# Moving bias rows out of TensorE in a gated cross-attention block with a feed-forward of experts

## The chip, the cores and the metric

One core of one Trainium2 chip runs the whole program. The metric is the time of one execution in microseconds (us); each number of the profile comes from one profiled execution.

## What is computed

The input x is 4096 rows of 256 numbers (16 sequences of 256). Two blocks are added to it, each behind a learned gate:

```
x = x + tanh(g_xattn) * xattn(ctx_1024, layernorm(x))
x = x + tanh(g_ffn)   * ffn(layernorm(x))
```

xattn makes a long convolution of a projected context, `dcwhz`, and then runs two feed-forward layers of the same form with it between them:

```
ffn_(x) = silu(norm(x) @ W1 + b1) @ W2 + b2 + x
xr = ffn_(x; 1)            # first pass
y  = ffn_(xr * dcwhz; 2)   # second pass
```

ffn is a mixture of 16 small experts per head, eight heads of 32 numbers: `h = x @ Wm + bm`, the logits are `h @ expert_emb`, every expert computes `gelu(h @ W1 + b1) @ W2 + b2`, and the best two by softmax weight are summed and multiplied by Wo. In this text b1b and b2b are the second layers' biases of the first and of the second pass, and bm is the heads' bias.

## The kernel before

The 4096 rows are worked in eight blocks of 512 (NB = 8), b = 0 to 7. Every engine has its program written out by hand, in program order; engines wait for one another by counting semaphores only. There are three stages.

The **first pass** (0 to about 190 us) is the loop `for s in range(1, NB + 1)`. Each round has layer2(s - 1), then layer1(s). From s = 4 on it also has the convolution, 32 chunks of it (`convs`), eight in each of the rounds 4 to 7. In round 7 the eight chunks come ahead of layer1. Each chunk c needs its taps: SP loads them with four DMAs (`load_T`, L334) into one of seven slots, after chunk c - 7 has been computed. After the taps SP loads the first two blocks of x for the second pass (`load_x(1, b)`, L322) in its round 7.

The **second pass** (about 190 to 345 us) is the loop `for s in range(NB)`. TensorE does layer2(8 + s - 1), the transposes of the third norm of block s - 2 (`third_turn`), layer1(8 + s), heads(s - 2), logits(s - 3) and the transposes of the gated block s + 1 (`gated_turn`). Around it:

- VectorE takes the statistics of block s + 1 (`gated_stats`, L850, L857, L863), GpSimd raises the variance to the power -1/2 (`power`, L1481), VectorE makes the shift from it (`norm_shift`, L876, 128x4 numbers), and ScalarE applies both (`normed`, L1350, four times 128x256). Then ScalarE copies the high half of a transpose (L1319), does eight Silu activations for layer1 (L1327, L1330) and two for the heads (L1344).
- GpSimd makes the low half of each layer1 tile (`layer1_lo`, L1487), and gates blocks 3 to 7 (`gate`, L1497).
- VectorE adds the gated block to x (`second_sum`, L1037), takes the sum of layer2 (`second_out`, L1043), makes the low half of the heads (`heads_lo`, L947), and ends a round with the logits less their maximum (L1054, L1057).
- SP loads x of block s + 1, and spreads the heads over partitions.

The **third stage** (about 345 to 845 us) runs the experts: 256 steps of `up` (L739), Gelu on ScalarE (L1460), `down` (L751), a weighting on VectorE (L1243) and a sum on GpSimd (L1554). heads(6) and heads(7) are done at its start.

A sum in PSUM begins with a bias in two places. Each `layer2` starts its two banks with a product of ones (ON) and a bias row (BR) over 33 partitions: partition 0 holds the high half of the bias, partition 32 the low half (L554, two products of 512 columns). Each `heads` starts each of its two banks in the same way (L636, one product of 512 columns each). Weights are kept 64 times as great (SC = 64).

Of the kernel before, what the change touches and what calls it, by code (L numbers as in the profile page):

```python
# [7 lines left out]
ALU = mybir.AluOpType  # L8
# [3 lines left out]
F16 = mybir.dt.float16  # L12
# [17 lines left out]
C_BP1, C_BP2, C_A, C_GX, C_GF, C_B2 = 16, 19, 21, 22, 23, 24  # L30
C_N = 40
# [86 lines left out]
def flamingo_kernel(nc, xd, ctxT, peT, wp1, wp2, win, w1a, w1b, w2a, w2b, wm, wo,  # L118
                    ew1, ew2, eb, cols, rows, ident, ramp, tvec, ones, out):
    with ExitStack() as ctx:  # L120
# [19 lines left out]
        BR = sb("BR", 768, F16)  # L140
# [12 lines left out]
        RVS = WK[0:33, 10240:11008]  # L153
# [123 lines left out]
        g_br, g_bo, g_xo, g_ac, g_cm = (sem("g_" + n) for n in ("br", "bo", "xo", "ac", "cm"))  # L277

# [39 lines left out]
        def sync_program(sp):  # L318
# [30 lines left out]
            sp.dma_start(RVS, rows[0:33, 768:1536]).then_inc(l_rv, 16)  # L349
# [23 lines left out]
            sp.dma_start(RB[:, :], rows[:, 1536:1792]).then_inc(l_bo, 16)  # L373
# [8 lines left out]
            for s in range(1, NB + 1):  # L382
# [9 lines left out]
                if s == NB - 1:  # L392
                    for b in range(2):
                        sp.wait_ge(v_nm, 8 - b)
                        load_x(1, b)
# [19 lines left out]
            for s in range(NB):  # L415
# [3 lines left out]
                if s >= 2:  # L419
                    spread_heads(s - 2)  # L420

# [43 lines left out]
        def tensor_program(pe):  # L465
# [83 lines left out]
            def layer2(j, w, halfway=None):  # L549

                o = [PB[:, 256 * t:256 * t + 256] for t in range(4)]
                bias = BR[0:33, 256 * (j // NB):256 * (j // NB) + 256].unsqueeze(1).broadcast_to([33, 2, 256])
                for h in range(2):
                    pe.matmul(PB[:, 512 * h:512 * h + 512].rearrange("p (t n) -> p t n", t=2), ON[0:33, 0:128], bias,  # L554
                              start=True, stop=False)
                for k in range(4):
# [3 lines left out]
                    for t in range(4):  # L560
                        for a, b in THREE:
                            m = pe.matmul(o[t], S[b][:, 512 * k + 128 * t:512 * k + 128 * t + 128],  # L562
                                          w[a][:, 1024 + 256 * k:1024 + 256 * k + 256],
                                          start=False, stop=(k == 3 and t % 2 == 1 and a + b == THREE[2]))
# [65 lines left out]
            def heads(b):  # L630
# [3 lines left out]
                for g in range(2):  # L634
                    bank = take_pt("head", b, g)
                    pe.matmul(bank, BR[0:33, 512 + 128 * g:640 + 128 * g], ON[0:33, :], start=True, stop=False)  # L636
                    for i, (k, (a, bb)) in enumerate((k, ab) for k in range(2) for ab in THREE):
                        m = pe.matmul(bank, WM[a][:, 256 * k + 128 * g:256 * k + 128 * g + 128], xt[bb][:, 512 * k:512 * k + 512],  # L638
                                      start=False, stop=(i == 5))
# [176 lines left out]
        def vector_program(ve):  # L816
# [108 lines left out]
            def heads_hi(b):  # L925
                ht = heads_of(b)
                for g in range(2):
                    ve.wait_ge(p_head, 2 * b + g + 1)
                    ve.tensor_scalar(ht["h"][:, 512 * g:512 * g + 512], pt("head", b, g), 1.0 / SC, None,
                                     ALU.mult).then_inc(v_hh, 1)  # L930
# [12 lines left out]
            def heads_lo(b):  # L943
                ht = heads_of(b)
                for g in range(2):
                    ve.wait_ge(*heads_high(b, g))
                    ve.scalar_tensor_tensor(out=ht["l"][:, 512 * g:512 * g + 512], in0=pt("head", b, g), scalar=1.0 / SC,  # L947
                                            in1=ht["h"][:, 512 * g:512 * g + 512], op0=ALU.mult,
# [85 lines left out]
            def second_sum(b):  # L1034
                xs = XS[b % 2]
                ve.wait_ge(l_x[1][b % 2], 16 * (b // 2 + 1))
# [75 lines left out]
            ve.wait_ge(l_cv, 16)  # L1112
# [526 lines left out]
```

## Time and profile before

| what | us |
|---|---|
| median of three executions | 841.16 |
| lowest and highest of them | 837.32, 841.23 |
| the profiled execution: its time | 846.9 |
| its span, first to last instruction | 845.1 |
| TensorE busy in it | 798.6 |
| ScalarE busy | 669.0 |
| VectorE busy | 526.3 |
| GpSimd busy | 497.8 |

Busy time is what instructions took, and matmuls overlap, so a busy TensorE need not be at its peak. The page also gives the chain of waits: the work that ended last, followed back. Of its span 82% lies on TensorE, 5% on ScalarE, 4% on VectorE, 3% on SP's queue, 3% on DMAs and 1% on GpSimd.

### The profile page before, as it was taken

To read this page: it belongs to the slowest core of one execution; us is meant where nothing else is said; L and a number is where in the kernel's file an instruction comes from. 1 tells how busy PE (TensorE), PEld (TensorE's weight loads), DVE (VectorE), ACT (ScalarE), POOL (GpSimd) and SP (SyncE) were. 2 spreads that over 40 slices of the span, in tenths; PEclk is the share of its full clock that TensorE was granted. 3 is DMA by queue.
4 is the path that set the end of the run, shared out by engine and by line. 5 is a ranking of instruction groups with operands and counts; after the bars stand their busy time and mean duration, and the time that the engine had idled before them with its cause. 6 is when DMAs were issued, how large, how long until landed. Compare 5 with 4: busy or idle time off the path is not lost.

```text
span 845.1 us, 23835 instructions
## 1 busy us (share of the span) xinstructions
PE 798.6 (94%) x9954; PEld 385.3 (46%) x9954; DVE 526.3 (62%) x983; ACT 669.0 (79%) x832; POOL 497.8 (59%) x390
## 2 busy tenths in 40 slices
PE   7999795979999998999899999999999999999997
PEld 2676463655655555433243443443434334433433
DVE  2898854547677685568366566565665665664444
ACT  3345572536577875769999999999999999999995
POOL 1175420207754433249578678778787787787674
PEclk9999896989999999999999999999999999999999
DMA  8890199891032222556455555545555545545551
GB/s 289 182 250 29 59 186 188 156 192 29 29 88 63 64 71 53 147 144 168 134 133 169 162 152 151 165 155 152 158 164 149 160 156 159 151 161 160 153 151 61
DMA packets 85027, 117.10 MB, mean 139 GB/s; under 512 B 13075, under 2 KB 65427, under 8 KB 84692
## 3 DMA queue, kind: packets, MB, share of 16 engines
q1 hardware_dynamic: 84920, 115.58, 52.8%
q8 instruction: 78, 1.28, 0.7%
q14 instruction: 29, 0.24, 0.1%
HBM read 101.32 MB, written 6.94 MB: 128 GB/s over the span
## 4 chain that ended last, share of the span: by engine, by line
PE 82%; ACT 5%; DVE 4%; SPq 3%; DMA 3%; issue 2%; POOL 1%; DVEq 0%; ACTq 0%
PE PB L751 25%; PE PA L739 17%; PE PT L739 8%; PE PB L562 8%; PE PA L545 7%; PE PT L638 2%; PE PB L761 2%; SPq L334 2%; PE PA L506 2%; PE PB L602 2%; PE PB L491 1%; DMA WK<-in_x 1%; PE PA L588 1%; PE PT L522 1%; DMA RA<-wpd 1%
## 5 line engine op out<-in xcount | busy, mean ns | idle before, releaser
L1554 POOL TENSOR_TENSOR WK<-WK 128x512 f32<-128x512 f32 x239 | 321.7, 1346 | 111.8 <-DVE WK L1243 101.6
L1460 ACT ACTIVATE WK<-PA 128x1024 f32<-128x1024 f32 x349 | 360.2, 1141 | 11.0 <-PE PA L739 10.4
L751 PE MATMUL PB<-WK,EW 128*32 128x512 f32 x2048 | 265.8, 594 | 0.4 <-DVE WK L1243 0.4
L739 PE MATMUL PA<-RA,EW 98*32 98x512 f16 x2792 | 201.5, 380 | 0.8 <-ACT WK L1460 0.8
L1460 ACT ACTIVATE WK<-PT 128x1024 f32<-128x1024 f32 x163 | 187.2, 1149 | 1.8 <-PE PT L739 1.4
L1487 POOL TENSOR_TENSOR WK<-WK 128x512 f16<-128x512 f32 x64 | 80.1, 1263 | 139.7 <-ACT WK L1330 137.7
L739 PEld LDWEIGHTS PA<-RA,EW 98*32 98x32 f16 x2792 | 67.6, 95 | 155.1 <-issue 80.0
L739 PE MATMUL PT<-RA,EW 98*32 98x512 f16 x1304 | 99.4, 381 | 4.5 <-ACT WK L1460 3.4
L751 PEld LDWEIGHTS PB<-WK,EW 128*32 128x32 f32 x2048 | 62.2, 111 | 53.1 <-DVE WK L1243 1.2
L1243 DVE SCALAR_TENSOR_TENSOR WK<-PB,CV,W2h 128x512 f32<-128x512 f32 x64 | 48.1, 751 | 50.1 <-PE PB L751 50.1
L1327 ACT ACTIVATE WK<-PA,CV 128x512 f16<-128x512 f32 x64 | 44.1, 689 | 44.3 <-PE PA L545 43.4
L1481 POOL TENSOR_TENSOR SM<-SM 128x4 f32<-128x4 f32 (+1 forms) x24 | 32.4, 1348 | 78.7 <-DVE SM L890 45.8
L1243 DVE SCALAR_TENSOR_TENSOR WK<-PB,CV,W2l 128x512 f32<-128x512 f32 x64 | 48.0, 751 | 45.7 <-PE PB L751 45.7
L1243 DVE SCALAR_TENSOR_TENSOR WK<-PB,CV,DC 128x512 f32<-128x512 f32 x64 | 47.9, 748 | 36.8 <-PE PB L751 36.3
L739 PEld LDWEIGHTS PT<-RA,EW 98*32 98x32 f16 x1304 | 32.1, 96 | 77.2 <-issue 36.4
L1243 DVE SCALAR_TENSOR_TENSOR WK<-PB,CV,W1h 128x512 f32<-128x512 f32 x64 | 47.7, 746 | 28.2 <-PE PB L751 28.2
L562 PE MATMUL PB<-W2h,WK 128*128 128x256 f16 x256 | 45.0, 282 | 0.2 <-POOL WK L1487 0.2
L562 PE MATMUL PB<-W1h,WK 128*128 128x256 f16 x256 | 44.1, 279 | 0.0
L1330 ACT ACTIVATE WK<-PA,CV 128x512 f32<-128x512 f32 x64 | 43.9, 686 | 0.0
L545 PE MATMUL PA<-WK,W1h 128*128 128x512 f16 x128 | 39.4, 391 | 0.0
L545 PE MATMUL PA<-WK,W2h 128*128 128x512 f16 x128 | 38.1, 379 | 0.0
L562 PE MATMUL PB<-W2l,WK 128*128 128x256 f16 x128 | 36.1, 282 | 0.0
(209 smaller groups left out, 1081.9 us busy)
## 6 DMA issues: line engine op xcount, KB each, us to landing
RA<-wpd SPq DMA_DIRECT2D x128, 134.1 KB, 5.8
W1h<-wtd SPq DMA_DIRECT2D x128, 128.0 KB, 2.7
DC<-wtd SPq DMA_DIRECT2D x128, 128.0 KB, 2.7
W2h<-wtd SPq DMA_DIRECT2D x128, 128.0 KB, 2.7
W2l<-wtd SPq DMA_DIRECT2D x128, 128.0 KB, 2.8
WK<-in_x SPq DMA_DIRECT2D x15, 512.0 KB, 3.9
RA<-DC SPq DMA_DIRECT2D x96, 64.0 KB, 2.0
out<-WK SPq DMA_DIRECT2D x16, 256.0 KB, 2.8
```

The source lines that it names most:

```text
L334: sp.dma_start(slot(c)[p0:p0 + K1, :, :, :].rearrange("p q i n -> p (q i) n"), src).then_inc(l_T[c % TR], 16)
L545: m = pe.matmul(pa, w[a][:, 512 * k + 128 * n:512 * k + 128 * n + 128], xt[b][:, 512 * k:512 * k + 512], start=(i == 0), stop=(i == 5))
L562: m = pe.matmul(o[t], S[b][:, 512 * k + 128 * t:512 * k + 128 * t + 128], w[a][:, 1024 + 256 * k:1024 + 256 * k + 256], start=False, stop= ...
L739: m = pe.matmul(pre(k)[32 * j:32 * j + 32, 512 * q:512 * q + 512], EW1[0:98, 128 * e + 32 * j:128 * e + 32 * j + 32], TS[0:98, h, 512 * b: ...
L751: m = pe.matmul(o[32 * q:32 * q + 32, :], EW2[:, 32 * e:32 * e + 32], hb[:, 512 * q:512 * q + 512], start=True, stop=True)
L1243: ve.scalar_tensor_tensor(out=dst, in0=po("down", n), scalar=col(C_B2 + e), in1=WB[n // 2 % 4][:, 512 * (n % 2):512 * (n % 2) + 512], op0= ...
L1327: ac.activation(S["h"][:, 512 * n:512 * n + 512], pa, ACT.Silu, scale=1.0 / SC, bias=col(bcol + n))
L1330: ac.activation(SF[n], pa, ACT.Silu, scale=1.0 / SC, bias=col(bcol + n)).then_inc(a_silu, 1)
L1460: ac.activation(HB[n % NH][:, 1024 * p:1024 * p + 1024], pre(k)[:, :], ACT.Gelu, scale=1.0 / SC).then_inc(a_gelu, 1)
L1481: po_.tensor_tensor(SM[:, o:o + n], SM[:, o:o + n], SM[:, 6:7].broadcast_to([128, n]), ALU.pow).then_inc(g_pow, 1)
L1487: po_.tensor_tensor(sl, SF[n], sh, ALU.subtract).then_inc(g_slo, 1)
L1554: po_.tensor_tensor(AC[g], AC[g], PR[m % 3], ALU.add).then_inc(g_ac, 1)
```

## The change

- The second pass's layer2 (j >= 8) has no bias product. Its first product starts the bank. The bias b2b, times tanh(g_xattn), is added to x instead: GpSimd adds a row to each block of x as it has been loaded (`biased_x`, a tensor_tensor of 128x1024 through the helper `add_row`), eight times, and `second_sum` on VectorE waits for that (g_xb) and no longer for the load.
- heads has no bias product. The bias bm, times 64, is a column per half (C_BM), added as the result leaves PSUM: by ScalarE (Identity with a bias where it was Copy with a scale) for the blocks 0 to 5, and by VectorE in heads_hi and heads_lo. The heads stay 64 times as great; the later scales become 1/64 of what they were, and the row of ones becomes 64.
- The first pass's bias products contract over all 128 partitions, where it was 33; the others of BR are zero.
- BR and its setup shrink from 768 to 256 columns. One small VectorE instruction on 128x2 numbers is added at the start.
- SP loads the first two blocks of x for the second pass one round earlier (in its round 6), and the row of bo late, after the last biased_x.

```diff
-        BR = sb("BR", 768, F16)
+        BR = sb("BR", 256, F16)
...
-            sp.dma_start(RVS, rows[0:33, 768:1536]).then_inc(l_rv, 16)
+            sp.dma_start(RVS, rows[0:33, 768:1024]).then_inc(l_rv, 16)
...
-            sp.dma_start(RB[:, :], rows[:, 1536:1792]).then_inc(l_bo, 16)
+            sp.dma_start(RB[:, :], rows[:, 1024:1280]).then_inc(l_bo, 16)
...
-                if s == NB - 1:
+                if s == NB - 2:
                     for b in range(2):
                         sp.wait_ge(v_nm, 8 - b)
                         load_x(1, b)
...
+            sp.wait_ge(g_xb, NB)
+            sp.dma_start(RB[:, :], rows[:, 1280:1536]).then_inc(l_bo, 16)
...
-                bias = BR[0:33, 256 * (j // NB):256 * (j // NB) + 256].unsqueeze(1).broadcast_to([33, 2, 256])
-                for h in range(2):
-                    pe.matmul(PB[:, 512 * h:512 * h + 512].rearrange("p (t n) -> p t n", t=2), ON[0:33, 0:128], bias,
+                bias = BR[:, :].unsqueeze(1).broadcast_to([128, 2, 256])
+                for h in range(2) if j < NB else ():
+                    pe.matmul(PB[:, 512 * h:512 * h + 512].rearrange("p (t n) -> p t n", t=2), ON[:, 0:128], bias,
                               start=True, stop=False)
...
-                    pe.matmul(bank, BR[0:33, 512 + 128 * g:640 + 128 * g], ON[0:33, :], start=True, stop=False)
                     for i, (k, (a, bb)) in enumerate((k, ab) for k in range(2) for ab in THREE):
                         m = pe.matmul(bank, WM[a][:, 256 * k + 128 * g:256 * k + 128 * g + 128], xt[bb][:, 512 * k:512 * k + 512],
-                                      start=False, stop=(i == 5))
+                                      start=(i == 0), stop=(i == 5))
...
-                    ve.tensor_scalar(ht["h"][:, 512 * g:512 * g + 512], pt("head", b, g), 1.0 / SC, None,
-                                     ALU.mult).then_inc(v_hh, 1)
+                    ve.tensor_scalar(ht["h"][:, 512 * g:512 * g + 512], pt("head", b, g), col(C_BM + g), None,
+                                     ALU.add).then_inc(v_hh, 1)
...
-                    ve.scalar_tensor_tensor(out=ht["l"][:, 512 * g:512 * g + 512], in0=pt("head", b, g), scalar=1.0 / SC,
-                                            in1=ht["h"][:, 512 * g:512 * g + 512], op0=ALU.mult,
+                    ve.scalar_tensor_tensor(out=ht["l"][:, 512 * g:512 * g + 512], in0=pt("head", b, g), scalar=col(C_BM + g),
+                                            in1=ht["h"][:, 512 * g:512 * g + 512], op0=ALU.add,
...
-                ve.wait_ge(l_x[1][b % 2], 16 * (b // 2 + 1))
+                ve.wait_ge(g_xb, b + 1)
...
-                    ac.activation(ht["h"][:, 512 * g:512 * g + 512], bank, ACT.Copy, scale=1.0 / SC).then_inc(a_hh, 1)
+                    ac.activation(ht["h"][:, 512 * g:512 * g + 512], bank, ACT.Identity, bias=col(C_BM + g)).then_inc(a_hh, 1)
...
-                ac.activation(HB[n % NH][:, 1024 * p:1024 * p + 1024], pre(k)[:, :], ACT.Gelu, scale=1.0 / SC).then_inc(a_gelu, 1)
+                ac.activation(HB[n % NH][:, 1024 * p:1024 * p + 1024], pre(k)[:, :], ACT.Gelu, scale=1.0 / (SC * SC)).then_inc(a_gelu, 1)
...
+            def biased_x(b):
+
+                po_.wait_ge(l_x[1][b % 2], 16 * (b // 2 + 1))
+                add_row(XS[b % 2]).then_inc(g_xb, 1)
...
+            po_.wait_ge(l_bo, 16)
+            po_.wait_ge(a_tanh, 1)
+            po_.tensor_scalar(RB[:, :], RB[:, :], GX, None, ALU.mult).then_inc(g_rb, 1)
+            po_.wait_ge(g_rb, 1)
+            biased_x(0)
+            biased_x(1)
             layer1_lo(7, range(1))
...
             for s in range(NB):
                 if 1 <= s < NB - 1:
                     power(norm2(s + 1))
+                if s >= 2:
+                    biased_x(s)
                 layer1_lo(8 + s, range(2))
...
-        ("ones", np.ones((2, 32768), np.float16))]
+        ("ones", np.full((2, 32768), SC, np.float16))]
```

**GpSimd, from the end of round 1 to the end of round 2 of the second pass.** WK is x in L1496 and the low halves elsewhere; XR is the gated block; RB is the bias row; L1481, L1487 and L1497 of before are L1486, L1492 and L1502 in the changed kernel. Before:

```order
L1497 TENSOR_TENSOR XR<-XR,DC 128x1024 [waits v_dc,v_out]
L1481 TENSOR_TENSOR SM<-SM 128x4 [waits v_ep]
L1487 TENSOR_TENSOR WK<-WK 128x512 [waits a_silu] x2
L1481 TENSOR_TENSOR SM<-SM 128x4 [waits v_ep]
L1487 TENSOR_TENSOR WK<-WK 128x512 [waits a_silu] x2
L1497 TENSOR_TENSOR XR<-XR,DC 128x1024 [waits v_dc,v_out]
```

and now:

```order
L1502 TENSOR_TENSOR XR<-XR,DC 128x1024 [waits v_dc,v_out]
L1486 TENSOR_TENSOR SM<-SM 128x4 [waits v_ep]
L1496 TENSOR_TENSOR WK<-WK,RB 128x1024 [waits l_x10]
L1492 TENSOR_TENSOR WK<-WK 128x512 [waits a_silu] x2
L1486 TENSOR_TENSOR SM<-SM 128x4 [waits v_ep]
L1492 TENSOR_TENSOR WK<-WK 128x512 [waits a_silu] x2
L1502 TENSOR_TENSOR XR<-XR,DC 128x1024 [waits v_dc,v_out]
```

The added row, L1496 on 128x1024, stands right behind the `power` of the next block and ahead of the first two low halves. It stands so in rounds 2 to 6; in round 7 there is no such `power` ahead of it, and blocks 0 and 1 are done ahead of the low halves of the first pass's last block.

**SP, at the last taps of the first pass.** RA<-wpd are taps, WK<-in_x are blocks of x; L334 and L322 are L335 and L323 in the changed kernel. Before:

```order
L334 DMA RA<-wpd 30x8x286 [waits p_conv]
L334 DMA RA<-wpd 30x8x286 x3
L334 DMA RA<-wpd 30x8x286 [waits p_conv]
L334 DMA RA<-wpd 30x8x286 x3
L322 DMA WK<-in_x 128x4x256 [waits v_nm] x2
L398 DMA RA<-in_ones 2x32768 [waits v_out,p_conv]
```

and now:

```order
L335 DMA RA<-wpd 30x8x286 [waits p_conv]
L335 DMA RA<-wpd 30x8x286 x3
L323 DMA WK<-in_x 128x4x256 [waits v_nm] x2
L335 DMA RA<-wpd 30x8x286 [waits p_conv]
L335 DMA RA<-wpd 30x8x286 x3
L399 DMA RA<-in_ones 2x32768 [waits v_out,p_conv]
```

The two loads of x have moved ahead of the taps of the last chunk, number 31.

## Rows read from the trace of the kernel before

**Rows 1.** The page: busy time of the engines, and what the DMAs moved in 40 slices.

```profile
PE 798.6 (94%) x9954; PEld 385.3 (46%) x9954; DVE 526.3 (62%) x983; ACT 669.0 (79%) x832; POOL 497.8 (59%) x390
GB/s 289 182 250 29 59 186 188 156 192 29 29 88 63 64 71 53 147 144 168 134 133 169 162 152 151 165 155 152 158 164 149 160 156 159 151 161 160 153 151 61
```

**Rows 2.** The chain of waits from 140 to 200: start, length, what.

```profile
175.44 0.43 SPq L334
...
179.68 7.75 DMA RA<-wpd
```

**Rows 3.** The chain of waits in the second pass, and just behind it.

```profile
231.18 1.57 ACT WK L1350 x3
...
260.78 0.59 PE PB L554 x2
...
279.11 0.59 PE PB L554 x2
...
346.26 1.40 PE PT L638 x6
```

**Rows 4.** Timeline, TensorE at both kinds of bias product: start, duration of the group.

```profile
196.99 0.38 PE L545 MATMUL PA<-WK,W1l 128*128 128x512 f16 x1
197.30 0.60 PE L554 MATMUL PB<-BR,ON 33*128 33x512 f16 x2
197.83 0.39 PE L562 MATMUL PB<-W1h,WK 128*128 128x256 f16 x2
...
234.66 0.39 PE L636 MATMUL PT<-ON,BR 33*128 33x512 f16 x1
234.97 0.60 PE L638 MATMUL PT<-WK,WMh 128*128 128x512 f16 x2
...
239.67 1.16 PE L522 MATMUL PT<-ID,WK 128*128 128x128 f32 x8 [1.51 <-DVE DC L947]
```

**Rows 5.** Timeline, GpSimd in the second pass.

```profile
202.21 4.68 POOL L1497 TENSOR_TENSOR XR<-XR,DC 128x1024 f32<-128x1024 f32 x2
...
224.67 2.26 POOL L1487 TENSOR_TENSOR WK<-WK 128x512 f16<-128x512 f32 x2
...
229.37 1.01 POOL L1481 TENSOR_TENSOR SM<-SM 128x4 f32<-128x4 f32 x1
234.93 2.31 POOL L1487 TENSOR_TENSOR WK<-WK 128x512 f16<-128x512 f32 x2 [4.55 <-ACT WK L1330]
```

**Rows 6.** Timeline, VectorE at the small shift that frees the next norm, and a gate.

```profile
203.21 1.38 DVE L876 SCALAR_TENSOR_TENSOR SM<-SM 128x4 f32<-128x4 f32 x1
...
224.73 1.11 DVE L876 SCALAR_TENSOR_TENSOR SM<-SM 128x4 f32<-128x4 f32 x1 [3.13 <-POOL SM L1481]
...
230.41 0.16 DVE L876 SCALAR_TENSOR_TENSOR SM<-SM 128x4 f32<-128x4 f32 x1 [1.12 <-POOL SM L1481]
...
260.55 1.28 DVE L835 TENSOR_TENSOR WK<-PT,WK 128x512 f16<-128x512 f32 x2
```

**Rows 7.** Timeline, ScalarE and VectorE in one round of the second pass.

```profile
265.14 2.08 ACT L1350 ACTIVATE WK<-XR,SM 128x256 f32<-128x256 f32 x4 [2.60 <-DVE SM L876]
...
273.39 0.68 ACT L1330 ACTIVATE WK<-PA,CV 128x512 f32<-128x512 f32 x1
...
264.88 0.16 DVE L876 SCALAR_TENSOR_TENSOR SM<-SM 128x4 f32<-128x4 f32 x1 [1.12 <-POOL SM L1481]
...
278.27 0.69 DVE L1057 TENSOR_TENSOR DC<-PB,SM 128x512 f32<-128x512 f32 x1
```

**Rows 8.** Line L322 from 178 to 184, the loads of x: durations ns, starts us, landing us.

```profile
L322 SPq DMA_DIRECT2D WK<-in_x x2: 633/1098/1562, 180.3 to 181.0; - x2
...
DMA to landing us min/median/max: 8.2/8.5/8.9
```

**Rows 9.** Windows at half clock: length, busy time of the engines, PEclk, DMA share, GB/s.

```profile
183.40:193.60 10.20, 8.37 (x84) 4.60 (x85) 4.30 (x7) 1.68 (x3) 0.00 (x0) 0.51 0.53 125
241.40:244.80 3.40, 3.40 (x18) 2.46 (x18) 2.72 (x11) 2.03 (x5) 3.01 (x3) 0.52 0.33 77
```

More of the change, by code:

```diff
@@ L29 @@
 C_G1, C_BE1, C_B1A, C_G2, C_BE2, C_B2A = 0, 2, 4, 8, 10, 12
-C_BP1, C_BP2, C_A, C_GX, C_GF, C_B2 = 16, 19, 21, 22, 23, 24
-C_N = 40
+C_BP1, C_BP2, C_A, C_GX, C_GF, C_B2, C_BM = 16, 19, 21, 22, 23, 24, 40
+C_N = 42
 R_BIN, R_GLN, R_BLN = range(3)
@@ L152, in flamingo_kernel @@
         RZ = W2["l"][:, 0:1536].bitcast(F32)
-        RVS = WK[0:33, 10240:11008]
+        RVS = WK[0:33, 10240:10496]
         G1S, G2S = ([SM[:, 8 + 2 * j + k:9 + 2 * j + k] for k in range(2)] for j in range(2))
@@ L277, in flamingo_kernel @@
         g_br, g_bo, g_xo, g_ac, g_cm = (sem("g_" + n) for n in ("br", "bo", "xo", "ac", "cm"))
+        g_rb, g_xb = sem("g_rb"), sem("g_xb")
         def pt_freed(kind, i, k):
@@ L563, in layer2 @@
                                           w[a][:, 1024 + 256 * k:1024 + 256 * k + 256],
-                                          start=False, stop=(k == 3 and t % 2 == 1 and a + b == THREE[2]))
+                                          start=(j >= NB and k == 0 and t % 2 == 0 and a + b == THREE[0]),
+                                          stop=(k == 3 and t % 2 == 1 and a + b == THREE[2]))
                 m.then_inc(p_l2, 1)
@@ L1112, in vector_program @@
             ve.wait_ge(l_cv, 16)
+            ve.tensor_scalar(CV[:, C_BM:C_BM + 2], CV[:, C_BM:C_BM + 2], SC, None, ALU.mult)
             ve.tensor_scalar(SM[:, 8:10], CV[:, C_G1:C_G1 + 2], SC, None, ALU.mult)
@@ L1365, in exp @@
                 ac.wait_ge(s_ts[b], 128)
-                ac.activation(weighed(b), ranked(b), ACT.Exp, scale=1.0 / SC).then_inc(a_exp, 1)
+                ac.activation(weighed(b), ranked(b), ACT.Exp, scale=1.0 / (SC * SC)).then_inc(a_exp, 1)
             ac.wait_ge(l_cv, 16)
@@ L1535, in pool_program @@
                 if n == 2:
-                    po_.wait_ge(l_bo, 16)
-                    po_.wait_ge(a_tanh, 1)
+                    po_.wait_ge(l_bo, 32)
                     po_.tensor_scalar(RB[:, :], RB[:, :], GF, None, ALU.mult).then_inc(g_bo, 1)
@@ L1606 @@
         byp(a[X + "b2a"]), byp(bp1), byp(a[X + "bp2"][tap]), one(a[X + "a"]),
-        one(a["g_xattn"]), one(a["g_ffn"]), np.tile(a[F + "b2"].T, (4, 1))], axis=1)
+        one(a["g_xattn"]), one(a["g_ffn"]), np.tile(a[F + "b2"].T, (4, 1)),
+        byp(a[F + "bm"])], axis=1)
     rows = np.broadcast_to(np.concatenate([
-        a[X + "b_in"], a[X + "g_ln"], a[X + "beta_ln"], a[X + "b1b"], a[X + "b2b"], a[F + "bm"],
-        a[F + "bo"]])[None, :], (128, 7 * 256)).copy()
+        a[X + "b_in"], a[X + "g_ln"], a[X + "beta_ln"], a[X + "b1b"], a[X + "b2b"],
+        a[F + "bo"]])[None, :], (128, 6 * 256)).copy()
     for i in range(3):
```

## The prediction

> **What bounds the kernel now.** I read the page first, then the chain of waits, then the timelines of single engines in the second pass, then the DMAs, then the clock. TensorE is busy for 798.6 of 845.1 us [rows 1], and 82% of the chain lies on it, so every product taken away looks like gain. The chain shows where that is not so. At the end of the first pass it leaves TensorE: SP issues taps back to back from 175.44, and the chunk that is last waits for a landing of 7.75 us that ends at 187.43 [rows 2]. In the rounds 0 to 2 of the second pass it runs over ScalarE, VectorE and GpSimd (one piece of ScalarE starts at 231.18 [rows 3]), while TensorE stands 1.51 us idle ahead of 239.67 [rows 4]. In the rounds 3 to 7 it is TensorE's again, with one short detour per round. The bias products of two such rounds start at 260.78 and 279.11, so a round takes 18.33 us [rows 3]. heads(6) at the start of the third stage is on the chain too (346.26) [rows 3]. Behind that, nothing of the third stage is changed but scales.
>
> **What TensorE saves.** Two bias products of layer2 take 0.60 us as a group, the second starting 0.216 behind the first (0.60 less the 0.38 of one product). The last full product starts at 196.99 and would be followed at 197.21; the bias starts at 197.30. It would be over at 197.73; the next starts at 197.83 [rows 4]. So besides 0.43 us of columns there are two gaps of 0.10, one at each change between 33 and 128 rows. A product of heads costs the same way 0.216 plus two gaps: from 234.66 to 234.97 it is 0.31 [rows 4], with the gap ahead 0.41. TensorE's work falls by 8 x 0.63 = 5.0 us for layer2 of the second pass, 16 x 0.41 = 6.6 for the heads, and 8 x 0.20 = 1.6 for the gaps in the first pass, where the columns stay. In all 13.2 us. The Trainium skill, page "TensorEngine Tiling (Array Packing)", Key Properties, says that a change of tiling mode drains the TensorEngine; by that rule the gaps are real and go, and the trace agrees with its 0.10 us at each. Without it the first pass would give nothing.
>
> **Where the saving lies on the path.**
> 1. First pass: the chain has the bias products of the rounds 1 to 4 and 6 on it, 5 x 0.20 = 1.0; later rounds hide it behind the taps. VectorE may take part of it, so I take **-0.6** (0 to -1.0).
> 2. Rounds 0 and 1 of the second pass: **0**. The other engines set the end (0 to -1.3, both layer2 biases).
> 3. Rounds 3 to 6, TensorE's by the chain: layer2 0.59 to 0.63 and two heads 0.82, so 1.41 each, a round of 16.92. What comes next is worked out below.
> 4. Behind the last waits: part of layer2(14) 0.3, heads(5) 0.8, part of layer2(15) 0.4, heads(6) and heads(7) 1.6. Together **-3.1** (-2.0 to -3.7).
>
> **What GpSimd gets.** Eight additions of 128x1024. The nearest row is the gate of the same size, 4.68 for two, so 2.35 each [rows 5]: 18.8 us in all. GpSimd has room: in round 2 its `power` ends at 230.38, and it then waits 4.55 us until 234.93 for ScalarE [rows 5]. Nor is x late, since it was loaded a round earlier. Counted as engine time the addition is hidden. But it is placed right behind `power`, at the moment when VectorE wants to make the small shift L876 from the same result. Alone the shift takes 0.16 us (230.41, 264.88) [rows 6, 7]. Where GpSimd went straight on with another large operation it took 1.11 us (224.73 to 225.84), just the time of the first of GpSimd's two low halves (2.26 for two, from 224.67) [rows 5, 6]. At 203.21 it took 1.38 and ended at 204.59, and the first of the two gates ended at 202.21 + 2.35 = 204.56 [rows 5, 6]. So VectorE waits until GpSimd's whole instruction is over. With 2.35 us in that place the shift is 2.3 us late in each of the rounds 2 to 6. The Trainium skill, page "GPSIMD Engine Reference", Key points, says that GpSimd shares its SBUF interfaces with VectorE and contends with instructions that have two SBUF inputs; the shift is one, and the rows agree.
>
> What waits for the shift: ScalarE's norm of the next block, and behind it in ScalarE's queue everything of the round; in VectorE's queue the routing, second_out and the rest.
> - Round 2: ScalarE is the chain from 231.18 [rows 3]. +2.3 less the 0.6 that TensorE saves at the end: **+1.7** (0 to +2.3).
> - Rounds 3 to 6. The loop without TensorE is: from VectorE's 260.55 to the shift at 264.88, 4.3 [rows 6, 7]; 0.3 to ScalarE; the norm 2.1, a transpose's high half 1.1, eight activations at not under 0.57 each (4.6), the heads 1.1; then VectorE up to the end of L1057 at 278.96, 2.0 from the heads. That is 15.4. With 2.3 for the wait it is 17.7, against 16.92 for TensorE and 18.33 now. In round 4 and 6 VectorE itself is full: it has four or five routing operations of 0.69, and I count 16.0 us of work in round 4, with 2.3 more again 18.3. In round 5 ScalarE has a table load and the exponentials. So the rounds come out at -0.6 to +0.7 each. I take **0** for all four (-2.4 to +2.8).
> - The heads' activation reads a bias column. No row has this form; between 0 and 0.1 each, as the Silu with a bias, 0.68 [rows 7], has over the 0.6 of a plain copy. **+0.3** (0 to +1.0).
>
> **What SP's order costs.** SP's queue is backed up at 175.44, so the two loads of x (512 KB each) will be issued at about 177.7, ahead of the last chunk's four tap loads. Before, they were issued at 180.3 and 181.0 and landed 8.2 to 8.9 us later, so at 189.2 to 189.9 [rows 8], while the taps were in at 187.43 [rows 2]. The bytes are the same and the queue is full, so whoever is last is in at about 189.4: **+2.0** on the chain. If the order in the queue did not count it would be 0. If both x had to pass whole at 289 GB/s [rows 1] it would be +3.6. The late load of bo and its wait on g_xb cost nothing: the eighth addition is done in round 7, long before the third stage needs SP. The smaller BR setup and the one VectorE instruction of some 0.16 us lie beside TensorE's first products: 0.
>
> **The clock.** From 183.4 to 193.6 and from 241.4 to 244.8 the granted clock is at half (1.2 GHz of 2.4) [rows 9]. Both follow idle time of TensorE, the second the 1.51 us ahead of 239.67 [rows 4]. The change makes both idle times longer by about 2 us. A stretch of 3.4 us at half costs 1.7. I count one more: **+1.7** (0 to +6.8, four).
>
> **Sum.** -0.6 + 0 - 3.1 + 1.7 + 0 + 0.3 + 2.0 + 1.7 = +2.0 us. Against the profiled execution's 846.9 us that is 848.9; that execution was 0.7% above the median of the three, 841.16, and I put the difference on the median: **843 us**. A measurement of this kernel can tell about 0.5% (4.2 us) from no change, so this is no change.
>
> **Rivals.**
> - A, the shift does not wait: either the shift wins the race with the addition (it starts 0.03 us after `power` ends, GpSimd's next one no later), or the addition leaves gaps for it. Then round 2 gives -0.6 and the rounds 3 to 6 give 4 x -1.41 = -5.6. The sum is -0.6 - 3.1 - 0.6 - 5.6 + 2.0 and half a stretch of clock, 0.9: -7.0, or 834 us. For it: only two rows show the wait, and with other sizes. Against: both end exactly with GpSimd's instruction. Chance 0.20.
> - B, slower, by the clock: the idle time at the end of the first pass and of round 2 costs four stretches at half clock where I count one: three more by 1.7 on top of +2.0 is +7.1, or 848 us. It decides from three stretches on (+5.4); with two it is +3.7, under 0.5%. For it: TensorE's work gets thinner and its waits longer in the same places. Against: in the rounds 3 to 6 idle times of about 1 us cost no stretch. Chance 0.12. The SP order at its upper bound with two stretches gives +5.3, also slower: 0.10.
> - C, the order of x and taps does not count: 0 for +2.0, and 841 us. Chance 0.15, of it 0.05 with a small gain over 0.5%.
> - D, the forecast: 0.43.
>
> Faster by over 0.5%: A and a part of C, 0.25. Slower: B's two, 0.22. The same: 0.53. The range takes in A nearly whole and B: 834 to 848.
>
> **What will show it.** Right: the shift takes about 2.4 us in five rounds; rounds 3 to 6 stay near 18.3 us though TensorE has longer gaps; no 33-row product is left and the first pass's two take 0.60 with no gap around them; the last chunk's products start near 189.5; heads(6) follows `up` at once. Wrong: a shift of 0.2 us with the addition beside it, rounds near 17 us (rival A), or a last tap landing at 187.5 (rival C).

## The result and the profile after

The changed kernel takes 847.9 us (median of 6 runs, 844.6 to 849.57) where the kernel before takes 839.24 (6 runs): ratio 1.0095, 95% interval 1.0065 to 1.0126, so **about 8 us slower**. Timed once more beside 17 runs of the kernel before, it came to 1.0080 (1.0045 to 1.0115). 847.9 lies inside the range of 834 to 848, at its very end, and is not the case that I held likeliest. All ratios here leave out the few runs that lay over 1.5% above the fastest of their kernel (two of `gaps_filled`, 1620 and 4449 us, one of `moved_both`, 2574 us, and three of the kernel before); the medians hold them, which moves them by 0.4 us at most.

The two profiles hide the difference: 845.1 us of span before, 844.4 after. The profiled execution of before was one of its longest. What it has too much stands in the first pass: the last chunk of the convolution is summed up at 190.55 us there, and at 181.9 to 187.4 in the profiles of six other kernels with the same order of loads.

The page of the changed kernel, busy time of the engines and the lines of slices:

```profile
span 844.4 us, 23786 instructions
...
PE 786.7 (93%) x9922; PEld 385.5 (46%) x9922; DVE 538.7 (64%) x984; ACT 667.3 (79%) x832; POOL 515.9 (61%) x399
...
PEclk9999897979999999899999999999999999999999
```

TensorE is busy for 11.9 us less than in [rows 1], GpSimd for 18.1 us more, which is the size that the diff lets one expect (13.2 and 18.8). GpSimd's number repeats (514.9 in the second profile of the changed kernel); TensorE's has to be read with care, since its busy time grows where its clock is low (32 convolution products take 0.63 us as a group at 177.59 and 1.05 at 186.63, at half clock): `first_pass_alone`, below, has nearly the products of the kernel before and is busy for 790.8 us, where the kernel before is for 798.6. The time is in what these averages hide.

**The shift.** VectorE's timeline of the changed kernel, its small shift (L879, L876 before) in the rounds 2 and 3 and what stands behind it, and then GpSimd's in the same place:

```profile
228.59 2.31 DVE L879 SCALAR_TENSOR_TENSOR SM<-SM 128x4 f32<-128x4 f32 x1 [1.12 <-POOL SM L1486]
230.82 1.27 DVE L1047 SCALAR_TENSOR_TENSOR XR<-PB,SM,WK 128x1024 f32<-128x1024 f32 x1
...
245.79 2.30 DVE L879 SCALAR_TENSOR_TENSOR SM<-SM 128x4 f32<-128x4 f32 x1 [1.12 <-POOL SM L1486]
```

```profile
227.55 1.01 POOL L1486 TENSOR_TENSOR SM<-SM 128x4 f32<-128x4 f32 x1
228.52 2.35 POOL L1496 TENSOR_TENSOR WK<-WK,RB 128x1024 f32<-128x1024 f32 x1
...
244.75 1.01 POOL L1486 TENSOR_TENSOR SM<-SM 128x4 f32<-128x4 f32 x1 [0.52 <-DVE SM L866]
245.72 2.35 POOL L1496 TENSOR_TENSOR WK<-WK,RB 128x1024 f32<-128x1024 f32 x1
```

Four elements per partition take 2.3 us, from 0.16 [rows 6, 7]. The shift starts 0.07 us behind the addition and ends with it (230.90 and 230.87), in all five rounds 2 to 6. From the shift of round 2 to that of round 3 it is 17.2 us (14.9 before), and from there to that of round 6 it is 57.3 us (56.2 before).

**The end of the first pass.** VectorE's last two sums of the convolution, first of the changed kernel, then of the kernel before:

```profile
188.76 0.69 DVE L1010 TENSOR_REDUCE DC<-PB 128x256 f32<-128x512 f32 x1 [5.23 <-PE PB L606]
189.62 0.69 DVE L1010 TENSOR_REDUCE DC<-PT 128x256 f32<-128x512 f32 x1 [0.16 <-PE PT L606]
```

```profile
189.70 0.69 DVE L1006 TENSOR_REDUCE DC<-PB 128x256 f32<-128x512 f32 x1 [2.40 <-PE PB L602]
190.55 0.69 DVE L1006 TENSOR_REDUCE DC<-PT 128x256 f32<-128x512 f32 x1 [0.16 <-PE PT L602]
```

The first of the two is of the last chunk but one. Its transposes stand behind the last chunk's products in TensorE's program, so it waits for the last taps too; the wait is 2.8 us longer (5.23 against 2.40 idle). TensorE's rows at the last chunk's products, changed and before, show what it waits for:

```profile
186.63 1.05 PE L592 MATMUL PA<-RA 60*32 60x256 f16 x32 [3.82 <-DMA RA<-wpd]
```

```profile
187.56 1.05 PE L588 MATMUL PA<-RA 60*32 60x256 f16 x32 [0.99 <-DMA RA<-wpd]
```

The loads of x now stand ahead of these taps.

**The clock.** Busy time and granted clock in 20 us windows of the second pass (columns: window, length, TensorE, its weight loads, VectorE, ScalarE, GpSimd, then PEclk, DMA share, GB/s); first the changed kernel, then the kernel before:

```profile
250.00:270.00 20.00, 18.20 (x137) 11.72 (x135) 16.88 (x34) 13.17 (x25) 9.88 (x7) 1.00 0.26 69
270.00:290.00 20.00, 17.95 (x127) 11.51 (x125) 17.82 (x37) 16.18 (x28) 9.87 (x7) 0.91 0.35 87
290.00:310.00 20.00, 17.48 (x125) 11.46 (x124) 16.94 (x33) 13.25 (x25) 10.10 (x8) 0.91 0.19 47
310.00:330.00 20.00, 18.42 (x138) 11.77 (x137) 16.31 (x35) 13.20 (x23) 11.45 (x8) 1.00 0.25 67
330.00:350.00 20.00, 16.96 (x138) 10.89 (x136) 8.08 (x18) 14.69 (x20) 3.56 (x4) 0.83 0.39 106
```

```profile
250.00:270.00 20.00, 18.93 (x137) 11.52 (x136) 15.05 (x36) 13.62 (x24) 7.45 (x6) 1.00 0.25 67
270.00:290.00 20.00, 18.93 (x137) 11.54 (x136) 15.27 (x41) 17.26 (x29) 8.28 (x7) 1.00 0.36 93
290.00:310.00 20.00, 18.93 (x137) 11.35 (x135) 15.82 (x37) 14.46 (x26) 9.68 (x9) 1.00 0.27 66
310.00:330.00 20.00, 18.92 (x137) 11.32 (x136) 13.00 (x25) 11.71 (x21) 8.30 (x7) 1.00 0.17 41
330.00:350.00 20.00, 17.11 (x150) 9.97 (x152) 7.96 (x18) 13.28 (x19) 3.41 (x4) 0.91 0.51 132
```

Before, TensorE was busy for 18.93 of 20 us in the rounds 3 to 6 and never lost its clock. Now it is busy for 17.5 to 18.4, and three stretches of 3.4 us at half clock (1.2 GHz) are new: at about 278.8, at 299.3, and one more behind 336.8. In all 17.5 us of the second pass are at half clock, where there were 9.9 (3.1 of these are the end of the stretch that begins in the first pass [rows 9]).

A table of all kernels for the next section. "Second pass" is the distance in the profile from the last sum of the convolution to VectorE's last `norm_eps` (norm3 of block 7); "at half" is how much of it had the half clock, and "net" is the pass less half of that, as if TensorE had worked at full clock and had been the bound throughout. "Granted" is the median over the runs of the mean clock; for the kernel before it was 0.976, 0.978, 0.981 and 0.980 beside the four groups of experiments.

| kernel | median us | ratio to before (95%) | granted | second pass | at half | net |
|---|---|---|---|---|---|---|
| before | 839.2 | 1 | 0.976-0.981 | 157.6 | 9.9 | 152.7 |
| changed | 847.9 | 1.0095 (1.0065-1.0126) | 0.965 | 160.2 | 17.5 | 151.4 |
| changed, again | 845.9 | 1.0080 (1.0045-1.0115) | 0.970 | 162.0 | 22.7 | 150.7 |
| x_loads_early | 844.2 | 1.0053 (1.0024-1.0083) | 0.974 | 158.4 | 12.6 | 152.1 |
| add_moved | 839.0 | 0.9979 (0.9956-1.0002) | 0.973 | 150.7 | 6.7 | 147.3 |
| add_in_four | 838.2 | 0.9976 (0.9949-1.0002) | 0.974 | 155.9 | 16.6 | 147.6 |
| sum_left_out | 837.4 | 0.9963 (0.9936-0.9990) | 0.972 | 153.0 | 12.1 | 146.9 |
| gaps_filled | 841.6 | 1.0020 (0.9990-1.0050) | 0.976 | 157.2 | 9.2 | 152.6 |
| heads_bias_alone | 840.9 | 1.0016 (0.9987-1.0046) | 0.972 | 158.7 | 18.6 | 149.4 |
| heads_filled | 838.2 | 1.0000 (0.9972-1.0027) | 0.974 | 154.2 | 6.7 | 150.8 |
| first_pass_alone | 839.1 | 0.9990 (0.9955-1.0024) | 0.978 | 158.4 | 12.8 | 152.0 |
| moved_both | 836.4 | 0.9951 (0.9926-0.9976) | 0.974 | 155.9 | 16.7 | 147.5 |
| moved_filled | 835.3 | 0.9952 (0.9923-0.9981) | 0.975 | 153.4 | 8.8 | 149.0 |
| moved_filled_conv | 834.0 | 0.9940 (0.9912-0.9967) | 0.980 | 153.8 | 6.8 | 150.4 |

A profile is one execution, and the stretches differ between executions; the granted clock over all runs is the firmer column. The net column falls into groups all the same: 152 to 153 us where the second pass is that of before, 147 to 148 where the whole change is in it and the shift doesn't wait for it.

### The profile page after: what moved, and what is told of

Its sections match the earlier page's. It is cut to its first block, busy times and chain, and to the rows that moved or that the text cites. A ratio compares the mean times of both kernels' runs of the same rounds, so it can differ in the third digit from the quotient of the medians.

```text
span 844.4 us, 23786 instructions
## 1 busy us (share of the span) xinstructions
PE 786.7 (93%) x9922; PEld 385.5 (46%) x9922; DVE 538.7 (64%) x984; ACT 667.3 (79%) x832; POOL 515.9 (61%) x399
## 4 chain that ended last, share of the span: by engine, by line
PE 77%; ACT 7%; DVE 6%; DMA 3%; SPq 3%; issue 3%; POOL 1%; DVEq 0%; ACTq 0%
PE PB L754 25%; PE PA L742 17%; PE PT L742 8%; PE PB L565 7%; PE PA L548 6%; PE PB L764 2%; SPq L335 2%; PE PA L509 2%; PE PB L606 2%; PE PT L641 2%; DVE SM L879 1%; ACT WK L1335 1%; ACT WK L1332 1%; ACT WK L1355 1%; PE PB L494 1%
## 5 line engine op out<-in xcount | busy, mean ns | idle before, releaser
L1492 POOL TENSOR_TENSOR WK<-WK 128x512 f16<-128x512 f32 x64 | 79.7, 1260 | 99.5 <-ACT WK L1335 98.1
L1486 POOL TENSOR_TENSOR SM<-SM 128x4 f32<-128x4 f32 (+1 forms) x24 | 33.4, 1391 | 76.5 <-DVE SM L893 45.5
L565 PE MATMUL PB<-W2h,WK 128*128 128x256 f16 x256 | 49.7, 300 | 7.3 <-issue 5.6
L565 PE MATMUL PB<-W1h,WK 128*128 128x256 f16 x256 | 42.4, 273 | 0.0
L1355 ACT ACTIVATE WK<-XR,SM 128x256 f32<-128x256 f32 x32 | 16.6, 590 | 30.5 <-DVE SM L879 30.5
L565 PE MATMUL PB<-W2l,WK 128*128 128x256 f16 x128 | 38.3, 300 | 0.0
```

What stands on the lines that cost most here:

```text
L1355: a = ac.activation(dst[:, 256 * t:256 * t + 256], src[:, 256 * t:256 * t + 256], ACT.Identity, scale=SM[:, o + t:o + t + 1], bias=SM[:, o ...
L1486: po_.tensor_tensor(SM[:, o:o + n], SM[:, o:o + n], SM[:, 6:7].broadcast_to([128, n]), ALU.pow).then_inc(g_pow, 1)
L1492: po_.tensor_tensor(sl, SF[n], sh, ALU.subtract).then_inc(g_slo, 1)
```

## The experiments

**1. The addition away from the shift.** `add_moved`, GpSimd's part of the second pass:

```diff
-                if s >= 2:
-                    biased_x(s)
                 layer1_lo(8 + s, range(2))
...
-                if s + 5 < NB:
-                    gate(s + 5)
+                if s == 0:
+                    gate(5)
+                elif s < NB - 1:
+                    biased_x(s + 1)
+                    if s in (3, 4):
+                        gate(s + 3)
```

> The changed kernel, with GpSimd's additions to x for the blocks 2 to 7 one round earlier, behind the low halves of the round (blocks 6 and 7 of the gates go one round later to make room), so that none starts together with VectorE's small shift. Theory (the shift waits for the addition): the shift falls from 2.3 to 0.2 us, round 2 gets 1.7 us back, the rounds 3 to 6 come to about 17 us in place of 18.2 to 20, and the stretches at half clock in them go: 6 to 10 us faster than the changed kernel, so 838 to 842, level with the kernel before. Rival (what makes the change slow is the thinner work of TensorE, or the other 2.35 us of GpSimd's time beside VectorE wherever it stands): within 2 us of the changed kernel.

Measured: 839.0, ratio 0.9979 against 1.0095: 8.9 us faster than the changed kernel. The same work in another place, and the whole loss is gone. GpSimd does the same additions in 2.35 us each, the shift takes 0.16 again, and the rounds 3 to 5 keep their clock. From the shift of round 3 to that of round 6 it is 52.3 us, where the changed kernel takes 57.3 and the kernel before 56.2. VectorE's and GpSimd's timelines of this kernel, round 3:

```profile
245.71 0.16 DVE L879 SCALAR_TENSOR_TENSOR SM<-SM 128x4 f32<-128x4 f32 x1 [1.13 <-POOL SM L1486]
```

```profile
256.81 2.36 POOL L1496 TENSOR_TENSOR WK<-WK,RB 128x1024 f32<-128x1024 f32 x1
259.12 2.37 POOL L1502 TENSOR_TENSOR XR<-XR,DC 128x1024 f32<-128x1024 f32 x1
```

**2. The addition in four instructions.** `add_in_four`:

```diff
-                add_row(XS[b % 2]).then_inc(g_xb, 1)
+                for t in range(4):
+                    m = add_row(XS[b % 2][:, 256 * t:256 * t + 256])
+                m.then_inc(g_xb, 1)
```

> The changed kernel, with each addition to x in four instructions of 128x256 where it was one of 128x1024. If VectorE's shift waits for the end of the GpSimd instruction that runs, it takes about 0.6 to 0.7 us in place of 2.3 and the kernel gets 1.6 us per round back in the rounds 2 to 6 where the shift is on the path: 4 to 8 us faster than the changed kernel. If VectorE waits until GpSimd has no work at all left, the shift still takes 2.4 us and the time stays within 1 us.

Measured: 838.2, ratio 0.9976, 9.7 us faster than the changed kernel, a little more than expected. The place is the same as in the changed kernel and GpSimd's work is longer (2.78 for 2.35), but the shift waits for one piece alone, as these rows of VectorE and of GpSimd show:

```profile
226.31 0.68 DVE L879 SCALAR_TENSOR_TENSOR SM<-SM 128x4 f32<-128x4 f32 x1 [1.12 <-POOL SM L1486]
```

```profile
226.24 2.78 POOL L1496 TENSOR_TENSOR WK<-WK,RB 128x256 f32<-128x256 f32 x4
```

With 0.16 alone, 0.68 beside 128x256, 1.11 beside 128x512 and 2.31 beside 128x1024, the wait is the rest of one GpSimd instruction; VectorE gets in ahead of the next.

**3. The sum left out.** `sum_left_out` adds four columns in place of 1024; the second layer's bias of the second pass is left out but for these.

```diff
-                add_row(XS[b % 2]).then_inc(g_xb, 1)
+                po_.tensor_tensor(XS[b % 2][:, 0:4], XS[b % 2][:, 0:4], RB[:, 0:4], ALU.add).then_inc(g_xb, 1)
```

> The changed kernel with each addition of b2b cut from 128x1024 to 128x4 elements, so that the second layer's bias of the second pass is left out but for four columns; waits, semaphores and load order stay. If GpSimd's 2.35 us at the shift are the cost: the shift takes about 0.2 us, and the kernel is 8 to 10 us faster than the changed one, within 2 us of add_moved (839.0). If add_moved still pays for additions at their new place, this one is more than 2 us faster than it.

Measured: 837.4, 0.9963, within the interval of `add_moved`. Once out of the shift's way, eight additions of 2.35 us cost nothing that can be measured.

**4. The loads of x, alone.** `x_loads_early` is the kernel before with SP's order of the changed one:

```diff
-                if s == NB - 1:
+                if s == NB - 2:
                     for b in range(2):
```

> The kernel before, with one thing changed: SP issues the two loads of x for the second pass one round earlier, ahead of the last chunk's four tap loads. Nothing waits for x earlier than before. If the order in the queue costs what the prediction says, the last chunk's taps land about 2 to 3 us later and the kernel is slower by 2.0 us (+0.24%; upper bound +3.6). If the order does not count (rival C), it is at +0.0 and the taps land when they did.

Measured: ratio 1.0053 (1.0024 to 1.0083), +4.4 us (2.0 to 7.0), more than the +2.0 that I took; rival C is out. Ahead of the last chunk's products TensorE waits 4.92 us for the taps. The gap ahead of the sum of the last chunk but one is 6.33 us here and 5.23 in the changed kernel, where 2.40 stood before.

```profile
187.70 0.69 DVE L1006 TENSOR_REDUCE DC<-PB 128x256 f32<-128x512 f32 x1 [6.33 <-PE PB L602]
```

Over the profiles, the last sum starts at 181.9 to 187.4 us in the six other kernels with the late loads and at 186.1 to 190.8 in the seven with the early ones; their medians are 183.7 and 186.8.

**5. The heads' part, alone.** `heads_bias_alone` is the kernel before with, in essence (cut),

```diff
-                    pe.matmul(bank, BR[0:33, 512 + 128 * g:640 + 128 * g], ON[0:33, :], start=True, stop=False)
...
-                    ac.activation(ht["h"][:, 512 * g:512 * g + 512], bank, ACT.Copy, scale=1.0 / SC).then_inc(a_hh, 1)
+                    ac.activation(ht["h"][:, 512 * g:512 * g + 512], bank, ACT.Identity, bias=col(C_BM + g)).then_inc(a_hh, 1)
```

and the same bias in VectorE's `heads_hi` and `heads_lo`, with the scales behind it.

> The kernel before with only the part of the change for the heads: no bias product, the bias added by ScalarE as a column. TensorE's work falls by 16 x 0.41 = 6.6 us. If the rounds 3 to 6 are TensorE's, as the chain says, they give 4 x 0.82 = 3.3, and heads 5, 6 and 7 give 2.4, less 0.3 for ScalarE: 5.4 us faster (-0.64%). If those rounds are held by ScalarE and VectorE as much as by TensorE, only the 2.4 behind the last waits comes: -2.1 us (-0.25%). If the freed time lowers the clock, nothing or a loss of 1.7 to 3.4.

Measured: 1.0016 (0.9987 to 1.0046), no gain, with 6.6 us less to do for TensorE. In its profile 18.6 us of the second pass are at half clock against 9.9, and the granted clock is 0.972 against 0.976 in the same session. Net of the half clock the pass is 149.4 us against 152.7: a saving of 3.3 us is there, and the clock takes 4.4. That is bookkeeping on one profile each. Over the runs it comes out alike: one minus the clock, times the span, is 23.5 us (median) against 20.1, and the rest of the span 817.1 against 821.2. The next two test the clock.

**6. Work of no use in the gaps.** `gaps_filled`, TensorE ahead of layer2 in the rounds 3 to 7 of the changed kernel:

```diff
                 if s >= 1:
+                    if s >= 3:
+                        pe.wait_ge(a_silu, 4 * (8 + s - 1) + 1)
+                        for i in range(5):
+                            pe.matmul(PA[:, 0:512], W2["h"][:, 0:128], W2["h"][:, 0:512], start=True, stop=True)
                     pe.wait_ge(v_out, 8 + s - 1)
```

> The changed kernel with work of no use added: ahead of TensorE's wait for layer2's bank, in the rounds 3 to 7, five products of 128x512 into a bank that layer1 overwrites later (1.08 us each round at full clock), in a gap that is 1.26 to 1.41 us long in the profile of the changed kernel. Theory (TensorE's idle time in the rounds 4, 5 and 7 costs three more stretches at half clock, 1.7 us each): most of these stretches go, and the kernel is 2 to 5 us faster than the changed one (847.9) though it does more. Rival (the clock falls for another reason, or falls where TensorE has nothing to do anyway): 0 to 2 us slower.

Measured: 841.6, ratio 1.0020 (0.9990 to 1.0050) against the changed kernel's 1.0095: **6 us faster with 5.4 us more work** (5 us by the second measurement of the changed kernel). The shift still waits 2.3 us in five rounds; the granted clock is 0.976 for 0.965 and 0.970. The windows of this kernel and one row of its TensorE, the fill:

```profile
250.00:270.00 20.00, 19.40 (x141) 12.22 (x140) 18.11 (x38) 14.16 (x27) 12.02 (x9) 1.00 0.25 64
270.00:290.00 20.00, 19.23 (x160) 12.47 (x158) 17.41 (x37) 16.16 (x28) 10.25 (x8) 1.00 0.29 80
290.00:310.00 20.00, 16.86 (x123) 10.84 (x124) 17.18 (x35) 13.23 (x25) 10.75 (x9) 1.00 0.26 66
```

```profile
256.03 1.24 PE L706 MATMUL PA<-W2h 128*128 128x512 f16 x5
```

Where the time comes back can be read round by round, beside the second profile of the changed kernel (experiment 9). From one `second_out` of VectorE to the next that one takes 15.55, 17.57, 20.54, 17.26, 22.01, 16.15 and 23.24 us, and this kernel 15.53, 17.57, 20.56, 16.03, 22.16, 14.47 and 21.24. Three are shorter, by 1.2, 1.7 and 2.0 us, and in these three a stretch at half clock is missing or shorter here. The other four agree within 0.15 us, fill or not; in one of these a stretch went (at about 257) and gave nothing back.

So a good part of the loss goes through TensorE's clock. How the 9 us that `add_moved` gains divide is less sure. Taken as the time that the clock holds back (as in experiment 9), the two measurements of the changed kernel have 29.6 and 25.7 us, `add_moved` 22.6 and this kernel 20.2; what is left of the span is 817.4 and 817.8, then 814.0, and here 819.6. By that the wait costs 3 to 7 us by the clock and 3 to 4 by itself, and the fill gives back more clock than the wait had taken. (The fill also moves the moment at which TensorE reaches its waits; no run separates that from the clock.) The Trainium skill, page "TensorE: Matmul & The Clock Gate", Part 1, says that the clock is gated by how busy TensorE has been recently; the fill agrees with it, 0.965 to 0.970 granted without and 0.976 with.

The same on the heads' part, with three products a round, `heads_filled`:

> heads_bias_alone (840.9, level with the kernel before) and three products of no use of 128x512 ahead of layer2's wait in the rounds 3 to 7 (0.65 us each round at full clock). Theory (the heads' saving of about 3 to 5 us was there, and more stretches at half clock took it back: shortfall of the clock 23.5 us against 20.1 before): the shortfall returns to about 20 and the kernel is 2 to 4 us faster than heads_bias_alone. Rival (the rounds are not TensorE's, so there was nothing to give back): 0 to 2 us slower than heads_bias_alone.

Measured: 1.0000 (0.9972 to 1.0027) against 1.0016. The direction is the expected one, and the profile's second pass is 154.2 us with 6.7 at half clock, but the granted clock over the runs rose by 0.002 only, that of the kernel before was higher by 0.005 beside this one, and the intervals overlap. That the fill lifts the clock is not shown here. What the heads' part is worth alone stays open.

**7. The first pass's products over 128 rows, alone.** `first_pass_alone`:

```diff
-                bias = BR[0:33, 256 * (j // NB):256 * (j // NB) + 256].unsqueeze(1).broadcast_to([33, 2, 256])
+                rows = 128 if j < NB else 33
+                bias = BR[0:rows, 256 * (j // NB):256 * (j // NB) + 256].unsqueeze(1).broadcast_to([rows, 2, 256])
                 for h in range(2):
-                    pe.matmul(PB[:, 512 * h:512 * h + 512].rearrange("p (t n) -> p t n", t=2), ON[0:33, 0:128], bias,
+                    pe.matmul(PB[:, 512 * h:512 * h + 512].rearrange("p (t n) -> p t n", t=2), ON[0:rows, 0:128], bias,
```

> The kernel before with only the first pass's bias products over all 128 rows. Theory: the two gaps of 0.10 us at each of the 8 go, five of them on the path: 0.6 us faster (0 to 1.0), which this measurement can't tell from nothing; the profile should show the two products at 0.60 us as before and the products around them 0.22 us apart with no gap of 0.10.

Measured: 0.9990 (0.9955 to 1.0024), not to be told from nothing. The gaps are gone, as TensorE's timeline of this kernel shows: the last product of layer1 starts at 188.84, the bias 0.22 behind it, and layer2 0.43 behind that.

```profile
188.84 0.38 PE L545 MATMUL PA<-WK,W1l 128*128 128x512 f16 x1
189.06 0.59 PE L555 MATMUL PB<-BR,ON 128*128 128x512 f16 x2
189.49 0.38 PE L563 MATMUL PB<-W1h,WK 128*128 128x256 f16 x2
```

**8. Both costs undone.** `moved_both` is `add_moved` with SP's condition back at `s == NB - 1`; GpSimd adds to block 0 only ahead of `layer1_lo(7)`, to block 1 at the end of round 0, and VectorE gates block 5 behind `second_sum(0)`.

```diff
             biased_x(0)
-            biased_x(1)
...
-                if s == 0:
-                    gate(5)
-                elif s < NB - 1:
+                if s < NB - 1:
                     biased_x(s + 1)
...
                 second_sum(s)
+                if s == 0:
+                    gate(5)
```

> add_moved, and also the two loads of x back where they were before the change, behind the last chunk's taps; the addition for block 0 stays ahead of the last low halves of the first pass, that for block 1 goes to the end of round 0, and VectorE gates block 5 in its place. Theory (the shift's wait and the load order are the two costs, and both are now gone): 3 to 5 us faster than add_moved (839.0), so 834 to 836, and faster than the kernel before by 0.5 to 0.7%. Rival (the order in the queue is noise of the memory side): the same as add_moved within 1.5 us.

Measured: 836.4, ratio 0.9951 (0.9926 to 0.9976): faster than the kernel before, by 4.1 us. Against `add_moved` it is 0.28% better (2.4 us, 2.6 by the medians), a little under the 3 to 5 expected and with overlapping intervals; two other pieces of work moved with the loads, so it is no clean undoing of the order alone. Then the fill on top, three products a round (`moved_filled`), and at the end of the first pass too (`moved_filled_conv`):

```diff
+                for i in range({29: 8, 30: 8, 31: 6}.get(c, 0)):
+                    pe.matmul(CS[c % 2][:, i % 2, :], W1["h"][:, 0:128], W1["h"][:, 0:256], start=True, stop=True)
                 pe.wait_ge(l_T[c % TR], 64 * (c // TR + 1))
```

> moved_both (836.4, 0.9951 of before) and three products of no use of 128x512 ahead of layer2's wait in the rounds 3 to 7. Its profile has stretches of 3.4, 3.4 and 6.8 us at half clock in the second pass, 6.8 us of cost. Theory (clock): half of them go, 1 to 3 us faster than moved_both, about 834. Rival (with the wait gone the rounds are TensorE's, and added work only lengthens them): up to 3.2 us slower.

> moved_filled, and at the end of the first pass products of no use of 128x256 into the bank of the convolution, ahead of the wait for the taps: eight each for the chunks 29 and 30, six for the chunk 31 (0.9 and 0.65 us at full clock). There TensorE waits for the taps' landing, and stands at half clock for 10.2 us, over the last two chunks and half of layer1. Theory: the stretch starts later or is shorter, and the kernel is 1 to 3 us faster than moved_filled. Rival (the share of work in this place is so small that the fill doesn't lift the clock, or the fill itself delays the last chunks): 0 to 1.5 us slower.

Measured: 0.9952 and 0.9940 (0.9912 to 0.9967), medians 835.3 and 834.0. The first fill adds nothing to `moved_both`; the second is the best median of all, and its profile has no half clock at the end of the first pass, but neither step is outside the intervals, so neither expectation of 1 to 3 us is confirmed. That all three beat the kernel before is shown; their order is not.

**9. The changed kernel once more.**

> The changed kernel once more, unchanged, beside the kernel before on the same chip, for a second profile. Theory (wait, load order, clock): 0.65 to 1.3% slower than the kernel before again; the shift at 2.3 us in five rounds again; and again three or more stretches at half clock between 230 and 345 us where the profile of the kernel before has two. If the clock's stretches in the rounds 4, 5 and 7 were an accident of the first profile, they stand elsewhere or are fewer here, at the same time.

Measured: 1.0080, and 22.7 us of the second pass at half clock, in stretches at about 233.3, 257.2, 277.7, 315.3 and 335.7: other places than in the first profile in part, and more of them. Beside it on the same chip, the granted clock was 0.970 against 0.980. Taken as the time that the clock holds back (one minus the clock, times the span, median over the runs), that is 25.7 us against 16.7, +9.0, while what is left of the span falls from 820.7 to 817.8. So the change does save, and by this reckoning the clock takes three times as much. (Part of what it holds back falls where TensorE waits in any case.) One kernel alone shows what the clock is worth: of the 17 runs of the kernel before, the six with a granted clock of 0.986 took 834.3 to 835.8 us, and the six with 0.971 to 0.976 took 840.2 to 845.3. The changed kernel never came above 0.974.

## Why the prediction was right in its range and short of most of the loss

**The range held with luck.** I forecast +2.0 us and called it no change; measured are +8.0 and +6.7 by the two ratios. My upper end, 848, was 6.8 us above the 841.16 that I started from. The kernel before then came to 839.24 in six runs; on the 841.16 of the forecast the same ratio, 1.0095, would have given 849.2, outside. As a difference one of the two measurements lies above my range and the other at its edge.

**What held.** The shift waits for the whole of the addition: 2.31 us, predicted 2.4, rival A at 834 fell. The order of x and taps counts; rival C fell. My sum for the second pass at full clock (-3.1, +1.7, 0, +0.3) was -1.1; net of the half clock it is 151.4 and 150.7 us in the two profiles against 152.7, -1.3 and -2.0 (the pass as measured ends ahead of heads(7), so it is not quite the same sum). In round 2 the wait adds 2.3 us from shift to shift, where I took +1.7. The heads' activation with a bias takes 0.66 to 0.74 us against 0.60, in my bounds. The first pass's -0.6 can be neither confirmed nor refuted.

**The term that was furthest off is "The clock", "I count one more: +1.7".** The profile has 7.6 us more at half clock in the second pass (+3.8), the second profile 12.8 (+6.4), and over the runs of experiment 9 the clock holds back 9.0 us more. The mechanism was named, but I charged it to the ends of the first pass and of round 2, where the rows showed half clock already [rows 9], and took the rounds 3 to 6 as proof that short idle times are free. They were free in rounds where TensorE was busy for 18.93 us of 20; the change took work out of just these rounds and put the shift's wait into them. The busy share alone doesn't tell where it falls: `add_moved` is busy for 17.4 to 18.7 us of 20 between 250 and 310 us and keeps its clock there, while `add_in_four` and `moved_both`, without the long wait too, have a stretch at about 292. The term "rounds 3 to 6: 0" compared two lengths at full clock, 17.7 against 18.33, and did not ask at which clock TensorE would do its part. Experiment 6 tests this cause by itself: the fill alone gives 5 to 6 us back.

**A second term was too small:** "What SP's order costs", +2.0. Alone it measured +4.4 (interval 2.0 to 7.0), and undone, with the reserve said in experiment 8, 2.4 to 2.6; the medians of the last sum's start, 186.8 and 183.7, are 3.1 apart. My own upper bound, +3.6, lies among these. I also had the place wrong: the loads of x were issued at 173.9 and 174.5 in the changed kernel, not at 177.7, and the last chunk's products started at 186.63, not near 189.5. The profile of before that I worked from was late at this place (187.56, where `first_pass_alone`, with the same loads, has 179.76), so times taken from it do not carry over.

With these two, -1.3 and +3.8, or -2.0 and +6.4, for the second pass and +3.0 for the order, a value between these, give +5.5 and +7.4, against 6.7 to 8.0 measured. It is rival B by its mechanism and its time (848 us), though not by the place where it charged the clock, mixed with the SP order near its upper bound; to the two together I gave 0.22. What spoke for it was in the forecast itself: TensorE's waits longer in every round and its work thinner. What I set against it was evidence from a denser kernel.

## What to carry to other kernels

Ask of work that is moved to an engine with room not only how long it takes but beside which instruction it starts: here a 2.35 us operation in each of five rounds, behind a small result that another engine wants at once, cost 9 us, and a few rows later in the same queue, or cut in four, it cost nothing that could be measured. Where TensorE is the bound with little to spare, work taken off it and waits put between its products can come back as a lower clock; compare the granted clock over all runs before calling a saving hidden, and try the kernel with useless products in the gaps as a test of it. A load with slack, put ahead of the one that the chain waits for, is not free: two of 512 KB cost 2.4 to 4.4 us here.

## What the runs showed that I had not expected

Twenty-five products of no use (5.4 us of columns), added with nothing else changed but the wait that clears their bank, made the changed kernel 5 to 6 us faster. Where the stretches at half clock fall differs between two executions of one kernel (17.5 and 22.7 us of the second pass in all), so one profile does not price them; the granted clock over the runs does. And VectorE's small instruction waits for one GpSimd instruction only: between two back to back it gets in, so that four pieces with 0.43 us more work in all cost no more time than the addition moved away (838.2 and 839.0 us).
